# The stretch around a state space layer: half blocks transposed through two banks, logits in a third bank, the convolution summed lag by lag, and another order on VectorE and GpSimd

## The edit

The halves of a block are transposed into banks `xt_ps[0]` and `xt_ps[1]`, and the second half no longer waits for the first one's low part. The logits of phase 5 go to bank `h_ps`. The convolution is summed from the longest lag to lag 0, and `s4_lags` does some lags of a block at a time, so that those of older blocks stand earlier in TensorE's order. VectorE's additions (`combine`) are split in halves of a block around `turned_wide_lo`, its other calls are reordered, GpSimd's gathers are cut at other places around `rsqrt`, and ScalarE's order follows.

```diff
@@ -246,6 +246,12 @@
         up_ps = (xt_ps[1], h_ps)
         SUM, PACK = 256, 320
         S4_Y = (y_ps, gu_ps)
+
+        TURN = (xt_ps[0], xt_ps[1])
+
+        def logits_at(ph):
+            return h_ps if ph == 5 else xt_ps[0]
+
 
         ld_const = sem("ld_const")
         ld_x = [sem(f"ld_x{b}") for b in range(NBLK)]
@@ -454,6 +460,19 @@
                                                 ident[:, :])
                     last.then_inc(xT_ps, 1)
 
+            def turn_wide(ph, b, after):
+                i = LN[ph, b]
+                for h in range(2):
+                    pe.wait_ge(xn_done, TPB * i + 2 * h + 2)
+                    if h == 0:
+                        pe.wait_ge(*after)
+                    for t in range(2):
+                        for hc in range(HC):
+                            o = hc * 2 * P + t * P
+                            last = pe.transpose(TURN[h][:, o:o + P], xn[:, i % 2, 2 * h + t, hc * P:(hc + 1) * P],
+                                                ident[:, :])
+                    last.then_inc(xT_ps, 1)
+
             def logits(ph, b, after=None):
                 kind = KIND[ph]
                 e = EXPERTS[kind]
@@ -461,7 +480,7 @@
                 if after is not None:
                     pe.wait_ge(*after)
                 for t in range(TPB):
-                    o = xt_ps[0][:, t * e:(t + 1) * e]
+                    o = logits_at(ph)[:, t * e:(t + 1) * e]
                     for hc in range(HC):
                         if kind == 0:
                             last = pe.matmul(o, xf[:, hc, t * P:(t + 1) * P],
@@ -765,22 +784,25 @@
                                          start=False, stop=g == 1)
                 last.then_inc(o_ps_done, 1)
 
-            def s4_block(b):
-                pe.wait_ge(xT_lo_done, xlo_before(LN[4, b]) + 2)
+            def s4_lags(b, lags):
+
+                pe.wait_ge(xT_lo_done, xlo_before(LN[4, b - lags[-1]]) + 2)
                 if b == 0:
                     pe.wait_ge(diag_done, 1)
                     pe.wait_ge(sh_added, 4)
-                if b >= 2:
+                if b >= 2 and lags[0] == b:
                     pe.wait_ge(x_done[4], b - 1)
                 for t in range(TPB):
                     for hc in range(HC):
                         o = (t % 2) * HID + hc * P
-                        for lag in range(b + 1):
+                        for lag in lags:
                             last = split3(S4_Y[b % 2][t // 2][:, o:o + P],
                                           xT_hi[:, b - lag, hc, t * P:(t + 1) * P],
                                           xT_lo[:, b - lag, hc, t * P:(t + 1) * P],
-                                          diag_hi[:, lag, hc, :], diag_lo[:, lag, hc, :], lag == 0, lag == b)
-                last.then_inc(s4_ps_done, 1)
+                                          diag_hi[:, lag, hc, :], diag_lo[:, lag, hc, :],
+                                          t % 2 == 0 and hc == 0 and lag == b, lag == 0, group=False)
+                if lags[-1] == 0:
+                    last.then_inc(s4_ps_done, 1)
 
             def hand_out(ph):
                 pack_experts(ph)
@@ -852,18 +874,26 @@
             for b in range(SHARED_BEFORE[3], NBLK):
                 shared_block(3, b)
 
-            turn_block(4, 0)
-            s4_block(0)
-            turn_block(4, 1, turned(4, 0))
-            s4_block(1)
-            for b in range(NBLK):
-                turn_block(5, b, turned(4, 1) if b == 0 else chosen(5, b - 1))
-                if b + 2 < NBLK:
-                    turn_block(4, b + 2, turned(5, b))
-                logits(5, b, turned(4, b + 2) if b + 2 < NBLK else None)
+            turn_wide(4, 0, (s_prod, 4 * SCH))
+            s4_lags(0, (0,))
+            turn_wide(4, 1, turned(4, 0))
+            s4_lags(1, (1, 0))
+            turn_wide(5, 0, turned(4, 1))
+            s4_lags(2, (2, 1))
+            turn_wide(4, 2, turned(5, 0))
+            logits(5, 0)
+            s4_lags(2, (0,))
+            s4_lags(3, (3, 2, 1))
+            ranks(5, 0)
+            turn_wide(5, 1, turned(4, 2))
+            turn_wide(4, 3, turned(5, 1))
+            logits(5, 1, chosen(5, 0))
+            s4_lags(3, (0,))
+            ranks(5, 1)
+            for b in (2, 3):
+                turn_wide(5, b, turned(4, 3) if b == 2 else turned(5, 2))
+                logits(5, b, chosen(5, b - 1))
                 ranks(5, b)
-                if b + 2 < NBLK:
-                    s4_block(b + 2)
             hand_out(5)
             shared_block(5, 0)
             page_loop(5)
@@ -898,6 +928,13 @@
                     else:
                         a.activation(xT_at(ph, b)[0][:, :, 2 * h * P:2 * (h + 1) * P], src,
                                      ACT.Copy).then_inc(xT_hi_done, 1)
+
+            def turned_wide(ph, b):
+                i = LN[ph, b]
+                for h in range(2):
+                    a.wait_ge(xT_ps, 2 * i + h + 1)
+                    a.activation(xT_at(ph, b)[0][:, :, 2 * h * P:2 * (h + 1) * P],
+                                 TURN[h][:, :].rearrange("p (h n) -> p h n", h=HC), ACT.Copy).then_inc(xT_hi_done, 1)
 
             def route_exp(ph, b):
                 r, kind = route_no(ph, b), KIND[ph]
@@ -1119,21 +1156,12 @@
             for b in range(SHARED_BEFORE[3], NBLK):
                 shared_block(3, b)
 
-            scale_block(4, 0)
-            turned_block(4, 0)
-            scale_block(4, 1)
-            turned_block(4, 1)
-            scale_block(5, 0)
-            scale_block(4, 2)
-            for b in range(NBLK):
-                turned_block(5, b)
-                if b + 2 < NBLK:
-                    turned_block(4, b + 2)
-                if b + 1 < NBLK:
-                    scale_block(5, b + 1)
-                route_exp(5, b)
-                if b + 3 < NBLK:
-                    scale_block(4, b + 3)
+            for ph, b in ((4, 0), (4, 1), (5, 0), (4, 2), (5, 1), (4, 3), (5, 2), (5, 3)):
+                scale_block(ph, b)
+                if ph == 5 and b > 0:
+                    route_exp(5, b - 1)
+                turned_wide(ph, b)
+            route_exp(5, 3)
             token_pages(5)
             shared_block(5, 0)
             page_loop(5)
@@ -1174,6 +1202,15 @@
                                     xt_ps[0][:, :].rearrange("p (h n) -> p h n", h=HC),
                                     hi[:, :, 2 * h * P:2 * (h + 1) * P], ALU.subtract).then_inc(xT_lo_done, 1)
 
+            def turned_wide_lo(ph, b):
+                i = LN[ph, b]
+                hi, lo = xT_at(ph, b)
+                for h in range(2):
+                    v.wait_ge(xT_hi_done, xlo_before(i) + h + 1)
+                    v.tensor_tensor(lo[:, :, 2 * h * P:2 * (h + 1) * P],
+                                    TURN[h][:, :].rearrange("p (h n) -> p h n", h=HC),
+                                    hi[:, :, 2 * h * P:2 * (h + 1) * P], ALU.subtract).then_inc(xT_lo_done, 1)
+
             def choose(ph, b):
 
                 r, kind = route_no(ph, b), KIND[ph]
@@ -1184,7 +1221,7 @@
                 v.wait_ge(logits_ps, r + 1)
                 if kind == 1:
                     v.wait_ge(expd, r)
-                v.tensor_scalar(lb[kind][:, :, 0:e], xt_ps[0][:, 0:TPB * e].rearrange("p (t e) -> p t e", t=TPB),
+                v.tensor_scalar(lb[kind][:, :, 0:e], logits_at(ph)[:, 0:TPB * e].rearrange("p (t e) -> p t e", t=TPB),
                                 1.0 / XS if kind == 0 else XW, None, ALU.mult).then_inc(logits_sb, 1)
                 v.wait_ge(logits_sb, r + 1)
                 for t in range(TPB):
@@ -1595,35 +1632,38 @@
             page_loop(3)
 
             shared_block(3, 3)
-            for b in range(2):
-                combine(3, b)
-                normalise(4, b)
-            turned_lo(4, 0)
-            v.wait_ge(sh_added, NBLK)
-            combine(3, 2)
-            turned_lo(4, 1)
+            combine(3, 0)
+            normalise(4, 0)
+            combine(3, 1, 0, 4)
+            turned_wide_lo(4, 0)
+            combine(3, 1, 4, 8)
+            normalise(4, 1)
             add_s4(0)
             normalise(5, 0)
+            combine(3, 2, 0, 4)
+            turned_wide_lo(4, 1)
+            combine(3, 2, 4, 8)
+            turned_wide_lo(5, 0)
+            add_s4(1)
             normalise(4, 2)
-            turned_lo(5, 0)
-            add_s4(1)
-            turned_lo(4, 2)
             normalise(5, 1)
-            combine(3, 3)
+            combine(3, 3, 0, 4)
+            turned_wide_lo(4, 2)
+            combine(3, 3, 4, 8)
             choose(5, 0)
+            add_s4(2)
             normalise(4, 3)
-            turned_lo(5, 1)
-            add_s4(2)
+            turned_wide_lo(5, 1)
+            normalise(5, 2)
             first_keys(5, 0)
-            turned_lo(4, 3)
-            normalise(5, 2)
+            turned_wide_lo(4, 3)
             choose(5, 1)
-            turned_lo(5, 2)
             add_s4(3)
+            turned_wide_lo(5, 2)
```

(17 more changed lines are left out.)

## The program it belongs to

```python
x = L0_attn_hidden_states
x = x + 0.5 * _L0_ffn_ref(_layernorm(x), ...)      # phase 0: 32 experts, top 4
x = x + _L0_attn_ref(_layernorm(x), ...)           # phase 1: linear attention
x = x + 0.5 * _L0_ffn_ref(_layernorm(x), ...)      # phase 2
x = x + 0.5 * _L1_ffn_ref(_layernorm(x), ...)      # phase 3: 8 experts, top 2, and a shared expert
x = x + _L1_attn_ref(_layernorm(x), ...)           # phase 4
x = x + 0.5 * _L1_ffn_ref(_layernorm(x), ...)      # phase 5

def _L1_attn_ref(x, D_param, log_dt, A_real_log, A_imag, C_re, C_im):
    # the first axis of x, the 4 blocks, is the sequence: seq_len is 4, and each of the
    # 512 x 256 series is convolved on its own
    residual = x * D_param
    k = _s4d_kernel(log_dt, A_real_log, A_imag, C_re, C_im, seq_len)   # taps k[feature, lag]
    out = irfft(rfft(xb, n=n) * rfft(k, n=n), n=n)[..., :seq_len]      # causal convolution
    return out + residual

def _L1_ffn_ref(...):
    scores = sigmoid(xf @ gate_w.T)
    topk_w, topk_idx = top_k(scores, 2)
    ...
    return shared_out + routed_out
```

## Where the time went without the edit

| what | value |
|---|---|
| median of 3 runs | 1144.43 us (1141.01 to 1146.23) |
| the profiled execution: time | 1146.43 us |
| its span in the profile | 1144.5 us |
| TensorE busy, share of the span | 756.9 us, 66% |
| VectorE | 667.1 us, 58% |
| ScalarE | 461.6 us, 40% |
| GpSimd | 525.3 us, 46% |
| mean granted clock of TensorE | 0.846 |

### One profiled run, no edit

How to read it: one execution, slowest core, us unless ns; L and a number is a source line. 1 busy time by engine, 2 the same in 40 slices (tenths; PEclk the granted TensorE clock), 3 DMA queues, 4 the chain that set the end, 5 groups by cost and what they waited for, 6 DMA issues and landing times.

```text
span 1144.5 us, 19003 instructions
## 1 busy us (share of the span) xinstructions
PE 756.9 (66%) x5716; PEld 544.7 (48%) x5716; DVE 667.1 (58%) x1926; ACT 461.6 (40%) x1036; POOL 525.3 (46%) x622
## 2 busy tenths in 40 slices
PE   4436999550777863899962157689952453899746
PEld 3425777440445542677751034356732442566423
DVE  3595888344566448688733566756644536466444
ACT  4445765231444323676521134445512323355311
POOL 2636777417761000777724773074436301443171
PEclk9999999875888975899976577789995575999979
DMA  6515987823231000697773432044222200244241
GB/s 199 159 64 157 302 267 188 120 99 100 85 93 38 19 19 1 200 286 207 182 108 97 119 116 83 1 134 124 86 65 74 65 19 23 85 114 113 70 140 59
DMA packets 78014, 128.14 MB, mean 112 GB/s; under 512 B 11552, under 2 KB 55008, under 8 KB 77920
## 3 DMA queue, kind: packets, MB, share of 16 engines
q0 software_dynamic: 22176, 60.58, 22.0%
q1 hardware_dynamic: 55744, 66.34, 17.5%
HBM read 81.00 MB, written 45.88 MB: 111 GB/s over the span
## 4 chain that ended last, share of the span: by engine, by line
PE 42%; DVE 20%; DMA 13%; POOL 9%; issue 8%; ACT 7%; DVEq 0%; SPq 0%; ACTq 0%; POOLq 0%
POOL ring L1746 8%; DMA ytab_dram<-work 7%; PE gu_ps L594 3%; DMA ring<-rows_dram,x_idx 3%; PE h_ps L606 3%; PE gu_ps L596 3%; PE gu_ps L595 3%; PE xt_ps L453 3%; PE xt_ps L560 3%; PE y_ps L625 3%; DVE work L1258 3%; PE y_ps L627 2%; ACT xn L886 2%; PE y_ps L626 2%; PE gu_ps L427 2%
## 5 line engine op out<-in xcount | busy, mean ns | idle before, releaser
L1746 POOL DMA_INDIRECT ring<-rows_dram,x_idx x270 | 266.1, 986 | 243.8 <-DVE x_idx L1267 114.2
L1746 POOL DMA_INDIRECT ring<-ytab_dram,y_idx x192 | 185.0, 963 | 178.5 <-issue 82.3
L453 PE MATMUL xt_ps<-ident,xn 128*128 128x128 f32 x192 | 45.5, 382 | 185.6 <-ACT xn L886 126.0
L453 PEld LDWEIGHTS xt_ps<-ident,xn 128*128 128x128 f32 x192 | 31.0, 195 | 196.8 <-ACT xn L886 117.1
L1381 DVE SCALAR_TENSOR_TENSOR x<-ring,wk,x 128x256 f32<-128x256 f32 x192 | 85.3, 480 | 67.1 <-DMA ring<-ytab_dram,y_idx 67.0
L1321 DVE TENSOR_TENSOR work<-xt_ps,work 128x512 f16<-128x512 f32 (+1 forms) x174 | 98.9, 569 | 39.8 <-ACT work L946 39.0
L560 PE MATMUL xt_ps<-ident,ring 128*128 128x128 f32 x540 | 99.2, 291 | 23.0 <-DMA ring<-rows_dram,x_idx 21.5
L1339 DVE TENSOR_TENSOR work<-h_ps,work 96x256 f16<-96x256 f32 (+1 forms) x174 | 72.7, 418 | 64.6 <-ACT work L964 64.4
L946 ACT ACTIVATE work<-xt_ps 128x512 f16<-128x512 f32 (+1 forms) x174 | 87.2, 502 | 49.1 <-PE xt_ps L560 42.5
L886 ACT ACTIVATE xn<-x,shift,rstd 128x256 f32<-128x256 f32 x96 | 49.5, 588 | 140.3 <-POOL shift L1741 140.3
L594 PE MATMUL gu_ps<-w_hi,work 128*128 (+1 forms) x384 | 98.6, 257 | 0.0
(11 more groups left out here) (278 smaller groups left out, 1949.3 us busy)
## 6 DMA issues: line engine op xcount, KB each, us to landing
ytab_dram<-work SPq DMA_DIRECT2D x96, 256.0 KB
work<-w_dram SPq DMA_DIRECT2D x32, 320.0 KB, 3.6
ytab_dram<-work SPq DMA_DIRECT2D x78, 128.0 KB
rows_dram<-xn SPq DMA_DIRECT2D x16, 512.0 KB, 3.2
work<-late_dram SPq DMA_DIRECT2D x16, 304.0 KB, 4.8
ring<-rows_dram,x_idx POOLq DMA_INDIRECT x270, 4.2
ring<-ytab_dram,y_idx POOLq DMA_INDIRECT x192, 2.8
x<-x_dram SPq DMA_DIRECT2D x4, 512.0 KB, 6.6
```

The lines of the kernel that those rows point to most:

```text
L453: last = pe.transpose(xt_ps[0][:, o:o + P], xn[:, i % 2, 2 * h + t, hc * P:(hc + 1) * P], ident[:, :])
L1746: pool.indirect_dma_start(ring[:, n % RING, :], None, table, bass.IndirectOffsetOnAxis(idx, 0)).then_inc(landed[n % RING], 16)
```

## Timing with the edit

Run time went down by 2.5%.

| what | before | after |
|---|---|---|
| median of 3 runs | 1144.43 us | 1116.59 us (1111.74 to 1118.35) |
| ratio to before | | 0.9752, 95% interval 0.9725 to 0.978 |
| the profiled execution: time, span | 1146.43, 1144.5 us | 1111.74, 1109.9 us |
| TensorE busy | 756.9 us, 66% | 750.7 us, 68% |
| VectorE | 667.1 us, 58% | 665.2 us, 60% |

The account below looks back on a forecast made before the run. The prediction took latency to bound the kernel, with no engine busy for more than about half the stretch. Banks 12, early lags 8 and gathers 5 made 25 us, less 1 us for low-clock transposes: 1120 us, range 1110 to 1132.

Parts of the forecast that it names:

- What bounds the stretch: latency, no engine busy for more than about half of it: Between third expert stage and hand-out of the fourth, latency bounds: of 20 us VectorE is busy 10.67, TensorE 9.30.
- Two banks, 12 us at most: Transposes of half blocks: a bank each cuts 5.2 us per block to about 3.7, at most 12 us over eight blocks.
- Products of the convolution that need only older blocks run early, 8 us of about 10: TensorE, blocks 2 and 3: lags needing only older blocks fill waiting time, taking 8 of about 10 us off the chain.
- Gathers ahead of the reciprocal roots, 5 us: GpSimd: three gathers go ahead of block 0's reciprocal root; with the similar move in block 2, 5 us saved.
- Less 1 us for transposes that fall to the low clock: TensorE: transposes that ran at the high clock now run at the low one, 0.46 against 1.10 us; costs 1 us.
- Pays for small new waits, not more: VectorE's new order, additions split round low parts and phase 5 block 0 statistics earlier, only offsets small new waits.
- The way to the other side: moved work becomes the new chain, some 3 us a block: Ordered queues: moved lags and last four gathers of block 3 delay each block some 3 us; 1150 us; slower 0.06.

## Afterwards

### Why the prediction came out near, and the step that was wrong

1120 us was forecast (1110 to 1132), 1116.59 us were measured: 27.8 us less than before, where 24.4 were forecast. In the profiles the stretch from the end of phase 3's shared expert to the last choice of phase 5 fell from 103.05 to 71.60 us, and what lies behind it stayed at 190 us. The profiled execution after was the fastest of three, so the 31.45 us of the stretch may be some us too large.

**What bounds the stretch: latency, no engine busy for more than about half of it.** Right. VectorE was busy for 52.84 of 104.60 us before and for 52.12 of 73.25 us after (windows that reach just past the stretch at either end); the work stayed and the waits went. The Trainium skill says in "Perfetto Trace Analysis", section "Roofline", that a kernel with low matmul and low memory utilization is bound by latency, by stalls and dependencies. This trace agrees for the stretch before: TensorE was busy for 40.66 of 104.60 us and the DMA engines for a share of 0.16.

**Two banks, 12 us at most.** Right in mechanism and size. With one bank a half block goes round a ring: TensorE transposes it, ScalarE writes its high part, VectorE its low part, and only then may the other half be transposed. With the two banks alone in the old kernel the stretch was 12.3 us shorter. With one bank put back into the new kernel it was 9.9 us longer, and the old lap was there again: the low parts of the last block's halves started 2.59 us apart, against 0.98 us with two banks. Of the parts put back singly this is the largest. The Trainium skill, "PSUM — Partial Sum Buffer", section "Summary: rules for kernel authors", advises a different bank where PSUM is read while a matmul runs. The two banks do that: in the changed kernel the transposes of a block run from 867.83 to 869.93 us while ScalarE reads its first half from 868.98 us, and the 12.3 us are what it brought against taking turns on one bank.

**Products of the convolution that need only older blocks run early, 8 us of about 10.** Right in mechanism, too high in size: with the sums whole again the stretch was 5.3 us longer. Nearly all of that was block 3, where VectorE's wait for the sum grew from 1.21 to 6.29 us. Block 2's early products were worth at most 0.8 us, no more than two executions of the same code differed by, since VectorE was waiting for gathers at that point anyway. And a whole sum of block 3 ran its later products at the upper clock, where they start 0.056 us apart, not 0.107 as at the lower.

**Gathers ahead of the reciprocal roots, 5 us.** Right in size, and in mechanism for about half: with the old cuts put back the stretch was 6.0 us longer. 3.4 us of it came by the waits for the gathers behind the root of block 0, the first of 3.78 us. The rest came from the reverse, a root behind gathers: the root of phase 5 block 0 stood behind eight of them and VectorE waited 4.22 us for that block. VectorE's new order had brought its statistics forward, so this half belongs to the cuts and that order together.

**Less 1 us for transposes that fall to the low clock.** Not seen in the sum. The 64 transposes were busy for 14.40 us before and for 14.28 us after; some that had run fast ran slowly, and others the other way round.

**"Pays for small new waits, not more": the step that was wrong.** The prediction gave VectorE's new order, beyond the gathers, no net gain, and did not look at ScalarE's order. With all three orders put back the stretch was 12.1 us longer, 6 us more than the gathers explain. With VectorE's later calls alone put back it was 2.3 us longer, 1.5 of them behind the first moved call. The largest part is, by this reading, ScalarE's: in the kernel with all the old orders VectorE waited 3.98 us while ScalarE scaled the next block of phase 4, which had to wait for its shift, ahead of a high part that VectorE needed. With VectorE's later calls in the old order but ScalarE in the new one that wait was gone, and from the first choice to the last the stretch was 3.1 us shorter (27.52 against 30.65 us), with no order but ScalarE's different from there on. About 1 us ahead of that choice is left for the halved additions, little more than that scatter of 0.8 us. ScalarE's order was not put back by itself.

**The way to the other side: moved work becomes the new chain, some 3 us a block.** It exists, but small. The last four gathers of phase 3, now behind two reciprocal roots, are on the chain, and VectorE waits for them 0.54 + 0.81 + 0.95 + 1.62 = 3.9 us. The products of block 3 that now stand ahead of the ranks of block 0 delay nothing visible: VectorE's keys of block 0, which need the ranks, start at 901.47 us without a wait.

**The cause, then.** The time came out of waits between engines, not out of work, and most of it in two places: the ring through one bank, and calls that waited in an ordered queue ahead of ready ones. Put back one at a time, the banks cost 9.9 us, the early products 5.3 us and the three orders, the gathers among them, 12.1 us, 27.3 of the 31.45 us. The 4.1 us left were traced to no part; some may be scatter, and the logits' own bank was not tried by itself. That the forecast came so near is in part luck: its two mis-sized terms had opposite signs, the early products 3 us too high and the orders 6 us too low.

### What to carry to other kernels

Where no engine is busy for much over half of a stretch, count the laps of the dependency ring and give each half of a block a bank of its own; here that was worth 12 us without anything else. Then look in each strictly ordered queue for a call that waits ahead of one that is ready, on every engine: a scaling that waited for its shift held up a finished transpose by 4 us. A part of a sum that needs only old data is worth moving only where something waits for that sum; the same move brought 5 us in one block and under 1 us in another.

### What the runs showed of the hardware

- TensorE's granted clock rose inside one sum. In the kernel with whole convolutions the first 47 of block 3's 96 products started 0.107 us apart at a granted clock of 0.50 (1.2 GHz), and the other 49, after TensorE had been busy without a break, 0.056 us apart (a window of 3.30 us with a mean clock of 0.93, most of it at 2.4 GHz). In the whole stretch the mean was 0.61 before the change and 0.66 after it.
- The last of the four late gathers took 3.78 us from the start of its issue to its use, where one in the kernel before took 2.73 us. It started at 888.96 us, and a store of 512 KB, the scaled rows of phase 5 block 1, was issued at 888.64 us; that the store held it up was not tried.
